# First stage of a fused conditioning, MoE and FP8 feed-forward kernel: the conditioning weights picked by one-hot products on TensorE, and the PSUM evictions shared by ScalarE and VectorE

## The diff under test

The one-hot moves from 128 row partitions to 32: `hot` is now [32, 4 x 128], with four groups of eight partitions that each hold one quarter of the columns of the eight matrices. TensorE multiplies it by the table, in 32 products (8 for each of the four row groups), into banks 0 and 1 for all 128 samples at once. ScalarE copies bank 0 and VectorE bank 1 into `wrow`. The bias is one more product from the same one-hot, copied by VectorE instead of ScalarE. VectorE's products and sums group by group are gone. Of a group's four conditioned tiles ScalarE evicts the first two and VectorE the last two, and of its two transposed halves each evicts one. VectorE's first two `shared_weight_lo` now stand between the evictions of groups 5 and 6 and those that follow, and `shared_x_lo(0)` ahead of the eviction of group 7's transposed half. The inputs `front` and `table` are dropped, and `pick` grows to 32 rows of 420 words. The warm-up products before the first real one are 22 and no longer 33, and the 4 and 11 behind it are gone.

```diff
-            act.dma_start(front[:, :], front_in).then_inc(s("front_in"), 16)
             act.dma_start(pick[:, :], pick_in).then_inc(s("pick_in"), 16)
...
-            sp.dma_start(tabr[:, :, :].rearrange("p j e -> p (j e)"), table).then_inc(s("table_in"), 16)
...
-            pool.wait_ge(s("pick_in"), 16)
-            pool.tensor_scalar(hot_out[:, :], pick[:, 0:BATCH], pick[:, BATCH + CH:BATCH + CH + 1].bitcast(F32),
-                              pick[:, BATCH + CH + 1:].bitcast(F32), ALU.is_equal, ALU.mult).then_inc(s("out_ready"), 1)
...
+        def wait_rows(engine, i):
+            engine.wait_ge(s("xt_by_act"), (i + 1) * 2)
+            engine.wait_ge(s("xt_by_dve"), (i + 1) * 2)
+
+        def wait_xT(engine, i):
+            engine.wait_ge(s("xtT_by_act"), i + 1)
+            engine.wait_ge(s("xtT_by_dve"), i + 1)
+
+        def picked_half(h):
+            return (wrow[:, :, h * CH // 2:(h + 1) * CH // 2],
+                    bank[h][:, :].rearrange("p (d t) -> p t d", t=TILES))
...
-                for b in range(BPT):
+                for b in range(2):
                     act.wait_ge(s("cond_done"), i * BPT + b + 1)
                     act.activation(xtr_of(i)[:, b, :], bank[b][:, 0:D], ACT.Identity,
-                                   bias=bias[:, i * GT + b:i * GT + b + 1]).then_inc(s("xt_ready"), 1)
+                                   bias=bias[:, i * GT + b:i * GT + b + 1]).then_inc(s("xt_by_act"), 1)
...
-                for c in range(KC):
-                    act.wait_ge(s("T_done"), i * KC + c + 1)
-                    act.activation(xT_of(i)[:, c, :], bank[6 + c][:, :], ACT.Copy).then_inc(s("xtT_ready"), 1)
+                act.wait_ge(s("T_done"), i * KC + 1)
+                act.activation(xT_of(i)[:, 0, :], bank[6][:, :], ACT.Copy).then_inc(s("xtT_by_act"), 1)
...
-            act.wait_ge(s("bias_made"), 1)
-            act.activation(bias[:, :], bank[5][:, 0:TILES], ACT.Copy).then_inc(s("bias_ready"), 1)
+            act.wait_ge(s("picked"), 1)
+            act.activation(*picked_half(0), ACT.Copy).then_inc(s("rows_ready"), 1)
...
-            def weigh_rows(t0, t1):
-                link(dve.tensor_tensor(prod[:, 0:t1 - t0], *picks(t0, t1), ALU.mult))
-
-            def add_rows(t0, t1):
-                dve.tensor_reduce(wrow[:, t0:t1, :].rearrange("p t j -> p (t j)"),
-                                  prod[:, 0:t1 - t0].rearrange("p t j e -> p (t j) e"), AX.X, ALU.add
-                                  ).then_inc(s("rows_ready"), 1)
...
+            dve.wait_ge(s("pick_in"), 16)
+            shape = [CH, QUADS, BATCH]
+            dve.tensor_tensor(hot[:, :, :], pick[:, 0:BATCH].unsqueeze(1).broadcast_to(shape),
+                              pick[:, S_KEY:S_KEY + QUADS].bitcast(F32).unsqueeze(2).broadcast_to(shape), ALU.is_equal
+                              ).then_inc(s("hot_ready"), 1)
+
+            def conditioned(i):
+                for b in range(2, BPT):
+                    dve.wait_ge(s("cond_done"), i * BPT + b + 1)
+                    dve.tensor_scalar(xtr_of(i)[:, b, :], bank[b][:, 0:D], bias[:, i * GT + b:i * GT + b + 1], None, ALU.add
+                                      ).then_inc(s("xt_by_dve"), 1)
+
+            def keep_xT(i):
+                dve.wait_ge(s("T_done"), i * KC + 2)
+                dve.tensor_copy(xT_of(i)[:, 1, :], bank[7][:, :]).then_inc(s("xtT_by_dve"), 1)
...
+            dve.wait_ge(s("picked"), 2)
+            dve.tensor_copy(*picked_half(1)).then_inc(s("rows_ready"), 1)
+            dve.wait_ge(s("bias_made"), 1)
+            dve.tensor_copy(bias[:, :], bank[5][:, 0:TILES]).then_inc(s("bias_ready"), 1)
+            dve.wait_ge(s("bias_ready"), 1)
+            conditioned(0)
             for i in range(1, GROUPS):
-                weigh_rows(i * GT, (i + 1) * GT)
-                add_rows(i * GT, (i + 1) * GT)
-            shared_weight_lo(0)
-            shared_weight_lo(1)
+                conditioned(i)
+                keep_xT(i - 1)
+                if i == 5:
+                    shared_weight_lo(0)
+                if i == 6:
+                    shared_weight_lo(1)
             shared_x_lo(0)
+            keep_xT(GROUPS - 1)
             shared_weight_lo(2)
...
             def condition(i):
-                pe.wait_ge(s("rows_ready"), i + 1)
+                if i == 0:
+                    pe.wait_ge(s("rows_ready"), 2)
...
-            ones(WARM + WARM // 2)
-            pe.wait_ge(s("out_ready"), 1)
+            ones(WARM)
+            pe.wait_ge(s("pick_in"), 16)
+            pe.wait_ge(s("hot_ready"), 1)
+            for m in range(E):
+                for b in range(BPT):
+                    ins = pe.matmul(bank[m // 4][b * CH:(b + 1) * CH, m % 4 * P:(m % 4 + 1) * P].rearrange("p (q t) -> p q t", q=QUADS),
+                                    pick[:, S_TAB + m * CH:S_TAB + (m + 1) * CH].bitcast(F32),
...
+                if m % 4 == 3:
+                    ins.then_inc(s("picked"), 1)
             for j in range(GT):
...
-            ones(4)
             condition(0)
-            ones(WARM // 2)
```

More of the change, by code:

```diff
@@ L58 @@
 C_COLS = C_TOKEN + TILES
+QUADS = 4
+S_KEY = BATCH
+S_BIAS = S_KEY + QUADS
+S_TAB = S_BIAS + CH
+S_COLS = S_TAB + E * CH
 MIDDLE = TOK // 2
@@ L65, in tiles_of, with adaln_ffn @@
     return min(2, USED_TILES - 2 * i)
-def adaln_ffn(nc, front_in, pick_in, adapters, consts, table, x, gate, sw13, sw2, rw13, rw2, l1w, scal, wgate, wlin, out, kept, slots_out):
+def adaln_ffn(nc, pick_in, adapters, consts, x, gate, sw13, sw2, rw13, rw2, l1w, scal, wgate, wlin, out, kept, slots_out):
     x_t = x.rearrange("(g j p) f -> g p j f", j=GT, p=P)
@@ L101, in adaln_ffn @@
         early = [base[0]]
-        tabr = at("tabr", [P, CH, E], F32, early)
-        hot = at("hot", [P, TILES, E], F32, early)
         wrow = at("wrow", [P, TILES, CH], F32, early)
-        prod = at("prod", [P, GT, CH, E], F32, early)
+        hot = at("hot", [CH, QUADS, BATCH], F32, early)
         early[0] = base[0] + 4 * KC * SHARED * 4
-        front = at("front", [P, TILES + E], I32, early)
-        pick = at("pick", [E, BATCH + CH + 2], I32, early)
-        hot_out = at("hot_out", [E, BATCH], F32, early)
+        pick = at("pick", [CH, S_COLS], I32, early)
         xtr_last = at("xtr_last", [P, GT, D], F32, early)
@@ L266, in s @@
             return S[name]
-        for name in ("ids_in front_in pick_in table_in const_in shapes_in gate_in sw_in hot_ready rows_ready c_link c_prep out_ready bias_made bias_ready "
-                     "cond_done xt_ready T_done xtT_ready gate_spread raw_done raw_kept logit_psum "
+        for name in ("ids_in pick_in const_in shapes_in gate_in sw_in hot_ready picked rows_ready c_link c_prep bias_made bias_ready "
+                     "cond_done xt_by_act xt_by_dve T_done xtT_by_act xtT_by_dve gate_spread raw_done raw_kept logit_psum "
                      "m_sub m_exp r_ob r_rank r_digits r_lanes r_places r_listed r_perm r_expert sw_hi sw_split "
@@ L313, in keep @@
             def keep(g):
-                sp.wait_ge(s("xt_ready"), g * GT + GT)
+                wait_rows(sp, g)
                 sp.dma_start(kept_t[g], xtr_of(g)).then_inc(kept_early[g] if g < GROUPS - 2 else kept_late, 16)
@@ L393, in shared_x_hi @@
             def shared_x_hi(i):
-                pool.wait_ge(s("xtT_ready"), i * 2 + 2)
+                wait_xT(pool, i)
                 pool.tensor_copy(x_hi_of(i).rearrange("p a b -> p (a b)"), xT_of(i)[:, :, :].rearrange("p a b -> p (a b)")
@@ L479, in conditioned @@
                     act.wait_ge(s("bias_ready"), 1)
-                for b in range(BPT):
+                for b in range(2):
                     act.wait_ge(s("cond_done"), i * BPT + b + 1)
                     act.activation(xtr_of(i)[:, b, :], bank[b][:, 0:D], ACT.Identity,
-                                   bias=bias[:, i * GT + b:i * GT + b + 1]).then_inc(s("xt_ready"), 1)
+                                   bias=bias[:, i * GT + b:i * GT + b + 1]).then_inc(s("xt_by_act"), 1)
             def shared_x_hi(i):
-                act.wait_ge(s("xtT_ready"), i * 2 + 2)
+                wait_xT(act, i)
                 act.wait_ge(s("xs_hi"), i)
@@ L541, in _ @@
             act.wait_ge(s("sw_split"), KC)
-            act.wait_ge(s("xt_ready"), TILES)
+            wait_rows(act, GROUPS - 1)
             act.wait_ge(s("bias_ready"), 2)
@@ L717, in link @@
                 dve.wait_ge(s("c_link"), links[0])
[L720 to L729, removed]
-            def weigh_rows(t0, t1):
-                link(dve.tensor_tensor(prod[:, 0:t1 - t0], *picks(t0, t1), ALU.mult))
-            def add_rows(t0, t1):
-                dve.tensor_reduce(wrow[:, t0:t1, :].rearrange("p t j -> p (t j)"),
-                                  prod[:, 0:t1 - t0].rearrange("p t j e -> p (t j) e"), AX.X, ALU.add
-                                  ).then_inc(s("rows_ready"), 1)
-                selected[0] += 1
-                dve.wait_ge(s("rows_ready"), selected[0])
```

(44 more changed lines are left out.)

## The program it belongs to

```python
def L0_cond(x, subjects, weights, bias):        # x [128, 32, 256], 8 subjects, weights [8, 32, 32], bias [8, 32]
    w = weights[subjects]                       # one 32x32 matrix and one bias row for each of the 128 samples
    b = bias[subjects]
    return jnp.einsum('bct,bcd->bdt', x, w) + b[:, :, None]

def L0_ffn(x):                                  # 4096 tokens of 256
    scores = softmax(xt @ gate_w.T)             # 8 experts, the best two of each token
    y = sum over the two experts of  top_w * ((silu(xt @ w1[e].T) * (xt @ w3[e].T)) @ w2[e].T)
    z = (silu(xt @ sw1.T) * (xt @ sw3.T)) @ sw2.T          # shared expert, 352 wide
    return y + z

x = x + L0_ffn(L0_cond(x, itok_B_0_7, L0_cond_weights, fside_8xS_0))
x = x + L1_ffn(L1_cond(x, ..., itok_B_0_6))     # adapters of rank 16, then an FP8 feed-forward, 1024 wide
```

## Where the time went without the edit

| what | value |
|---|---|
| time, median of 3 runs | 419.14 us (418.96 to 420.9) |
| time of the profiled execution | 419.65 us |
| its span | 417.8 us |
| PE busy | 405.1 us (97%) |
| DVE busy | 317.3 us (76%) |
| ACT busy | 251.5 us (60%) |
| POOL busy | 192.0 us (46%) |
| granted TensorE clock | 0.999 of full speed |

### Its profile

One profiled execution on the slowest core, in us unless ns is written; L12 is line 12 of the kernel. 1 busy time (PEld: TensorE's weight loads), 2 busy tenths in 40 slices (PEclk: granted clock), 3 DMA queues, 4 the chain that ended last, 5 costly groups with the idle time before them and its releaser, 6 DMA issues.

```text
span 417.8 us, 8677 instructions
## 1 busy us (share of the span) xinstructions
PE 405.1 (97%) x2947; PEld 332.8 (80%) x2947; DVE 317.3 (76%) x733; ACT 251.5 (60%) x552; POOL 192.0 (46%) x194
## 2 busy tenths in 40 slices
PE   6889999999999999999999999999999999999996
PEld 5568788888899999999999998885675665756654
DVE  6997998997976776665666654859879788797955
ACT  3995566475356556556556554238557485584855
POOL 3410079702754454454445105637576575765110
PEclk9999999999999999999999999999999999999999
DMA  8999200000365555556566523222232323323022
GB/s 259 375 390 357 66 0 2 1 2 13 93 213 156 161 168 162 149 176 159 149 177 154 113 77 98 80 63 65 62 97 71 113 77 101 97 72 111 1 77 76
DMA packets 37291, 50.44 MB, mean 121 GB/s; under 512 B 4505, under 2 KB 30497, under 8 KB 37249
## 3 DMA queue, kind: packets, MB, share of 16 engines
q1 hardware_dynamic: 29904, 31.76, 22.3%
q0 software_dynamic: 6480, 17.70, 16.3%
q10 hardware_dynamic: 864, 0.43, 0.4%
HBM read 32.18 MB, written 17.69 MB: 119 GB/s over the span
## 4 chain that ended last, share of the span: by engine, by line
PE 78%; DVE 17%; ACT 2%; issue 1%; DMA 1%; DVEq 0%; ACTq 0%
PE bank L1179 16%; PE bank L1181 15%; PE bank L1180 15%; PE bank L1454 13%; PE bank L1469 5%; PE bank L1343 4%; DVE h L1087 3%; DVE prod L732 2%; DVE wrow L735 2%; PE bank L1381 2%; PE bank L1382 2%; PE bank L1363 2%; PE bank L1420 2%; DVE xal L1082 2%; DVE hsl L802 1%
## 5 line engine op out<-in xcount | busy, mean ns | idle before, releaser
L418 POOL DMA_INDIRECT xg<-kept,perm x71 | 68.6, 966 | 83.2 <-PE bank L1343 50.3
L1454 PE MATMUL bank<-h,wg 128*128 128x512 fp8e4 x256 | 65.3, 380 | 1.0 <-ACT ff L662 0.2
L425 POOL DMA_INDIRECT ga<-slots_out,slot x32 | 34.0, 1063 | 37.1 <-SPq L357 21.3
L1003 DVE TENSOR_TENSOR hrl<-bank,hrh 128x256 fp32r<-128x256 f32 (+1 forms) x36 | 15.1, 421 | 45.1 <-ACT hrh L601 45.1
L1179 PE MATMUL bank<-w13h,xgl 128*128 x142 | 48.9, 344 | 0.1
L1180 PE MATMUL bank<-w13l,xgh 128*128 x142 | 45.8, 322 | 0.0
L1181 PE MATMUL bank<-w13h,xgh 128*128 x142 | 45.8, 322 | 0.0
L425 POOL DMA_INDIRECT gb<-slots_out,slot x32 | 38.1, 1191 | 9.8 <-issue 9.8
L660 ACT ACTIVATE gel<-bank 128x512 bf16<-128x512 f32 x64 | 38.5, 602 | 6.7 <-PE bank L1454 3.3
L407 POOL TENSOR_SCALAR places<-cst,placef 128x72 f16<-128x72 f32 x28 | 26.4, 961 | 32.6 <-DVE placef L890 32.6
L1454 PEld LDWEIGHTS bank<-h,wg 128*128 128x128 fp8e4 x256 | 24.0, 98 | 21.4 <-DVE h L1087 2.8
(11 more groups left out here) (199 smaller groups left out, 1164.5 us busy)
## 6 DMA issues: line engine op xcount, KB each, us to landing
slots_out<-yr SPq DMA_DIRECT2D x35, 256.0 KB, 2.1
xres<-in_x SPq DMA_DIRECT2D x7, 512.0 KB, 8.2
kept<-xtr SPq DMA_DIRECT2D x7, 512.0 KB, 8.8
out_x<-fin SPq DMA_DIRECT2D x6, 512.0 KB, 2.8
w13raw<-in_rw SPq DMA_DIRECT2D x8, 352.0 KB, 5.4
w2raw<-in_rw SPq DMA_DIRECT2D x8, 256.0 KB, 6.5
wgst<-in_wgate SPq DMA_DIRECT2D x16, 128.0 KB, 2.6
xg<-kept,perm POOLq DMA_INDIRECT x71
```

The source lines that it names most:

```text
L418: pool.indirect_dma_start(out=xg[i % GATHERS][:, j, :], out_offset=None, in_=kept, in_offset=bass.IndirectOffsetOnAxis(perm[:, 2 * i + j:2 ...
L425: pool.indirect_dma_start(out=buf[:, g % 2, j, :], out_offset=None, in_=slots_out, in_offset=bass.IndirectOffsetOnAxis(slot[:, k, g * GT + ...
L1454: ins = pe.matmul(bank[bk][:, :], wg8[:, kk, half, c * P:(c + 1) * P], h8[:, k, kk, :], start=(kk == 0), stop=(kk == KC - 1))
```

## A guess before measuring

TensorE and the arrival of x were to pace the first stage in place of VectorE. A gain of 2.6 us, taken between 1.3 and 3.3 us plus a little for closing gaps, gave 416.5 us, range 414.0 to 418.9 us.

## On the chip

The kernel now needs 1.6% more time.

| what | before | after |
|---|---|---|
| time, median of 4 runs | 419.05 us (418.82 to 420.9) | 425.95 us (424.98 to 427.39) |
| ratio | | 1.0155 [1.0136, 1.0174] |
| the profiled execution and its span | 419.65, 417.8 us | 427.39, 425.4 us |

The account below looks back on a forecast made before the run.

Parts of the forecast that it names:

- The first group starts near 5.9 us as before: Start of the first stage: one-hot, products, copies and bias take about as long as the first product and sum did; no gain.
- The clock: TensorE starting on fewer warm-up products at a lower clock would hold the transposes up; named only as a risk.
- A group takes TensorE 2.3 us instead of 2.5, so the last condition starts at about 21 us: First stage: TensorE and the arrival of x pace the groups; the last condition moves from 24.39 to about 21 us.
- VectorE then has no two weight parts left to do at the end: End of the first stage: the shared expert's first product moves from 28.26 to about 25 us, 3.3 us earlier.
- Each engine is left with about 1.3 us of evictions a group: First stage: 20 us of VectorE work go; VectorE and ScalarE each keep about 1.3 us of evictions a group.
- The arrival of x and of the first expert's weights: Last x load estimated at 20 us; first expert's weights land near 28 us, leaving only 1.3 us to be had there.
- What is gained is kept: Behind the first stage TensorE is nearly always busy, so the gain, taken as 2.6 us, lasts to the end.
- The case named for the other side: Late weight part on VectorE or lower TensorE clock delays transposes, shifts DMA collisions: about 422 us; slower by over 0.5%, chance 0.07.

## Looking back

### Why the prediction was wrong

The kernel became 6.9 us slower by the medians (425.95 against 419.05, ratio 1.0155, which is 6.5 us), where 416.5 us was forecast. The main cause is that the new picking of the weights delays the start of the stage by 3 us and leaves TensorE at its lower clock: with the picking alone, and all evictions left on ScalarE, the kernel took 423.26 us, a ratio of 1.0092 or 3.9 us of the loss. The other 2.6 us (give or take 1.6) are what the sharing of the evictions costs where it was meant to pay. The faster pace that the sharing did bring was taken back by pauses of TensorE for want of instructions.

- **"The first group starts near 5.9 us as before": this step failed.** It was not read from a row: one-hot, products, copies and bias were taken to last as long as the first product and sum on VectorE. In fact the larger `pick` lands at 3.6 us, the one-hot takes 0.68 us, the 32 products 3.64 us, the copy 0.69 us, and the first condition starts at 8.87 instead of 5.90 us. With the warm-up products put back, the clock came up during the 32 products in one execution; there they took 2.18 us, and the condition still started at 7.61 us.
- **The clock** was put into the unlikely case only. TensorE had 22 warm-up products, then stood idle for about a microsecond before the picking; the eight transposes of the first group took 1.97 us and those of the second 1.69 us, not 1.09: the level of 1.2 GHz instead of 2.4, until before 16.8 us. In the kernel before, TensorE had 33 warm-up products and four more, the first condition took 0.72 us and the transposes 1.09 us from 9.5 us on. That the array starts throttled and activity releases it is what the Trainium skill says ("TensorE: Matmul & The Clock Gate", Part 1: The HAM clock gate); the trace agrees. Putting all warm-up products back was no sure remedy: five executions took 422.43 to 425.95 us, and in the profiled one the picking still took 3.64 us. On average it gave 0.5% both times that it was tried, alone (ratio 1.0155 to 1.0105) and on top of the later eviction (1.0096 to 1.0045), or 2.1 us, known to 1.7 and 1.0 us. The same cut in warm-up products in the kernel before cost only 0.5 us (ratio 1.0013), as TensorE did not pace the groups there.
- **"A group takes TensorE 2.3 us instead of 2.5, so the last condition starts at about 21 us": the pace was read rightly, and neither the sum nor the gain held.** From 5.9 us on, seven groups of 2.3 us lead to 22.0 us and not to 21, so by its own terms the step was worth 2.4 us and not over 3. Groups did run at 2.26 us, but after every 125 products (a group has 56) TensorE paused, by 0.66 and 1.11 us, so that 125 products took 6.3 us where the same ones unbroken take 4.7; at the pace of the kernel before, 2.5 to 2.75 us a group, they take 5.6 to 6.1 us. With the stores and the expert weights held back until the stage was over the DMA was idle, both pauses were gone, the last condition started at 26.36 instead of 27.69 us, and the first product of the shared expert at 30.12 instead of 33.15 us. So 3 of the 4.9 us by which that product is late go with the pauses. They are instruction supply behind a DMA that moves 380 GB/s. The Trainium skill has it that an engine's instruction memory is refilled in blocks of 16 KiB, 256 instructions, over a DMA queue of its own, at a cost that is "mostly hidden" ("Runtime: NRT & Kernel Launch", Instruction fetch mechanics). The size agrees: 125 products with their 125 weight loads lie between two pauses. The cost was not hidden here. What the pauses cost in the time of the whole kernel was not measured, since holding the expert weights back costs more behind the stage (429.32 us).
- **"VectorE then has no two weight parts left to do at the end": true, and beside the point.** VectorE now evicts half of the last group's transposes as well, and that eviction stands in its program ahead of the last weight part and the small work. It waited 2.69 us there, and the first hidden product came 8.4 us late (40.76 against 32.37 us) where TensorE was 4.9 us late. Moving this one eviction behind small work gave 423.92 us, 2.0 us back by the medians and 2.5 by the ratios; with the warm-up products put back it gave 2.5 us by the ratios again. That is nearly all of the 2.6 us of the sharing.
- **"Each engine is left with about 1.3 us of evictions a group":** it was 1.44 us on ScalarE and 1.57 us on VectorE, still less than a group's 2.26 us.
- **The arrival of x and of the first expert's weights**, which should have capped the gain, capped nothing: everything was later than both.
- **"What is gained is kept" held, with the sign turned:** 7.3 us late at the routing's rank product, 7.5 at the first routed eviction, 7.6 at the end of the profiled execution.
- The case named for the other side had both the clock and the waits in VectorE's order in it, at 422 us and with a chance of 0.07. Its mechanisms happened; the late start of 3 us and the pauses were missing from its sum.

With both remedies, warm-up products back and the one eviction later, the kernel took 422.32 us (ratio 1.0045): they take 4.6 of the 6.5 us, and 1.9 us stay. In the profiled execution of that kernel the first condition was still 1.7 us late.

Left open: how the 3.9 us of the picking alone divide. If the warm-up products are worth the same 2.1 us there as in the two comparisons above, 1.8 us are the late start itself; that kernel was not run. Evictions shared with that order mended (423.92 us) and not shared at all (423.26 us) are not told apart, their ratios being 1.0096 [1.008, 1.0113] and 1.0092 [1.0059, 1.0126].

### What to carry to other kernels

When work moves from a pacing engine to another, price the first result's whole path (load, one-hot, product, copy) from rows before the steady pace: here it was 3 us longer, and a pace 0.25 us a group faster could not pay for it in eight groups. A product that the whole stage hangs on should not come behind an idle TensorE; warm-up products ahead of it were worth 2.1 us here on average, but did not bring the clock up in every execution. Where the DMA is full, count the instructions that TensorE must be handed in a microsecond before counting on a faster pace of small products. Where two engines share evictions in program order, put the small independent work ahead of the eviction whose producer comes late.

### What was not expected of the hardware

- While the DMA engines are full (share 1.05 to 1.09, about 380 GB/s), TensorE can run out of instructions: pauses of 0.66 and 1.11 us, and with warm-up and order mended 1.31 and 1.10 us, inside groups without waits, 125 products apart, and none of them with the DMA idle. The time from the end of one pause to the end of the next stayed near 6 us: 6.27 in the kernel after, 6.24 with warm-up and order mended, 5.98 with the warm-up products alone put back. If that is a limit under a full DMA, a group of 56 products can't take less than an estimated 2.7 us; two pauses in a stage don't show it to be one, and with the picking alone or with only the later eviction the trace has one long pause, of 0.29 and 1.25 us. Nine pauses in six kernels all end 2.2 to 2.5 us after the start of a packet of 16 KB in the instruction queue. With the DMA idle the two packets came some 3.6 us ahead, and nothing stopped.
- 32 products of 32x32 weights and 128 columns, which are 64 in the trace, took 3.64 us and didn't bring the clock up; in one execution they took 2.18 us, with the clock coming up in their course. The granted clock read 1.00 in both, so at the start of an execution the level had to be read from the lengths of like products. A later fall did show in it: from 8 to 12 us of that one execution it read 0.64 and 0.51, and eight transposes took 1.77 us.
